# A new step order for a macaron layer (feed-forward, attention, feed-forward) on eight cores

## The edit

Only the text of the list is rewritten; no step is added or dropped, and the code of the steps stays. `constants` goes from behind `up 1 2` to the front, behind `weight 1`; `transpose 0-1` stand together ahead of `weight 2`; `base 0` to `base 2` go further back; `norm 6` goes ahead of `down 1 3 1`, the last part of `down 1`; `values 1 1` goes ahead of `max_rows 0`; `own_rows 0` goes forward to `maxima 3`; the 48 `sums` stand in 27 entries instead of 31. The diff is cut where attention is under way, behind the first `sums`, up to the last steps:

```diff
 ORDER_TEXT = """
-    stats 0-1, norm 0, weight 0, norm 1, half_bias, transpose 0, weight 1, base 0, weight 2, transpose 1,
-    weight 3, up 0 0-1, stats 2, weight 4, up 0 2-3, weight 5, up 0 4-5, norm 2, up 0 6, down 0 0 0, up 0 7,
-    transpose 2, stats 3, base 1, down 0 0 1, norm 3, down 0 1 0-1, stats 4, norm 4, down 0 2 0, transpose 3,
-    weight 6, down 0 2 1, down 0 3 0-1, stats 5, up 1 0, norm 5, transpose 4, weight 7, up 1 1, weight 8,
-    up 1 2, constants, transpose 5, up 1 3-5, qkv 0 0, mask_rows, parts 0 0, qkv 0 1, base 2, up 1 6-7,
-    qkv 0 2, down 1 0 0, parts 0 1, qkv 0 3, down 1 0 1, down 1 1 0-1, down 1 2 0, parts 0 2, stats 6,
-    parts 0 3, down 1 2 1, down 1 3 0-1, base 3, load_keys 0 0, load_queries 0 0, norm 6, stats 7, transpose 6,
-    values 0 0, norm 7, load_queries 0 1, values 0 1, transpose 7, maxima 0 0-2, qkv 1 0-1, load_keys 0 1,
-    maxima 0 3, parts 1 0, values 1 0, parts 1 1, maxima 0 4, qkv 1 2, parts 1 2, maxima 0 5, split_max 0,
-    qkv 1 3, max_rows 0, maxima 1 0-1, parts 1 3, maxima 1 2-3, split_max 1, maxima 1 4, load_keys 1 0,
-    maxima 1 5, maxima 2 0-2, max_rows 1, load_queries 1 0, maxima 2 3, scores 0, maxima 2 4-5, scores 1,
-    maxima 3 0, load_queries 1 1, maxima 3 1, values 1 1, maxima 3 2, sums 0, maxima 3 3, max_rows 2, scores 2,
...
-    down 2 0 1, transpose 9, down 2 1 0-1, up 3 0-4, store 1, up 3 5-6, store 2, up 3 7, down 3 0 0-1,
-    down 3 1 0-1, store 3, base 9
+    stats 0-1, norm 0-1, weight 0-1, constants, transpose 0-1, weight 2, stats 2, weight 3-4, half_bias,
+    up 0 0-2, stats 3, weight 5, up 0 3-5, norm 2, up 0 6-7, norm 3, weight 6, down 0 0 0, transpose 2,
+    down 0 0 1, down 0 1 0, weight 7, down 0 1 1, down 0 2 0-1, base 0, down 0 3 0, stats 4, base 1, norm 4,
+    transpose 3, down 0 3 1, stats 5, transpose 4, up 1 0-1, norm 5, up 1 2, base 2, weight 8, up 1 3-4,
+    mask_rows, transpose 5, up 1 5-6, qkv 0 0, parts 0 0, qkv 0 1, down 1 0 0, up 1 7, parts 0 1, qkv 0 2,
+    parts 0 2, base 3, qkv 0 3, parts 0 3, load_keys 0 0, down 1 0 1, down 1 1 0-1, stats 6, down 1 2 0-1,
+    load_queries 0 0, down 1 3 0, norm 6, down 1 3 1, stats 7, transpose 6, norm 7, values 0 0, load_keys 0 1,
+    values 0 1, transpose 7, load_queries 0 1, maxima 0 0-2, qkv 1 0, parts 1 0, qkv 1 1, maxima 0 3,
+    values 1 0, maxima 0 4, qkv 1 2, maxima 0 5, parts 1 1-2, qkv 1 3, values 1 1, maxima 1 0-1, max_rows 0,
+    maxima 1 2-5, split_max 0, maxima 2 0, parts 1 3, load_keys 1 0, maxima 2 1-2, scores 0, max_rows 1,
+    maxima 2 3, load_queries 1 0, scores 1, maxima 2 4-5, maxima 3 0, scores 2, split_max 1, maxima 3 1,
+    scores 3, load_queries 1 1, maxima 3 2, sums 0-1, maxima 3 3, own_rows 0, max_rows 2, scores 4, maxima 3 4,
...
+    project 2-3, stats 9, up 2 6-7, norm 9, down 2 0 0-1, transpose 9, store 2, down 2 1 0-1, up 3 0-7,
+    down 3 0 0, base 9, down 3 0 1, down 3 1 0-1, store 3
 """
```

More of the change, by code:

```diff
@@ L123 @@
-    maxima 1 5, maxima 2 0-2, max_rows 1, load_queries 1 0, maxima 2 3, scores 0, maxima 2 4-5, scores 1,
-    maxima 3 0, load_queries 1 1, maxima 3 1, values 1 1, maxima 3 2, sums 0, maxima 3 3, max_rows 2, scores 2,
-    load_keys 1 1, maxima 3 4, scores 3, maxima 3 5, scores 4, maxima 4 0-2, sums 1, scores 5, maxima 4 3,
-    sums 2-3, maxima 4 4-5, sums 4, max_rows 3, scores 6, maxima 4 6-8, scores 7, sums 5-6, scores 8,
-    maxima 4 9, scores 9, maxima 4 10-11, scores 10, maxima 4 12, sums 7, divide 0, maxima 4 13, split_max 2,
@@ new lines @@
+    maxima 2 3, load_queries 1 0, scores 1, maxima 2 4-5, maxima 3 0, scores 2, split_max 1, maxima 3 1,
+    scores 3, load_queries 1 1, maxima 3 2, sums 0-1, maxima 3 3, own_rows 0, max_rows 2, scores 4, maxima 3 4,
+    sums 2, maxima 3 5, maxima 4 0, scores 5, load_keys 1 1, split_max 2, maxima 4 1, sums 3, scores 6,
+    maxima 4 2-4, scores 7, sums 4, maxima 4 5-6, sums 5, max_rows 3, sums 6, divide 0, scores 8, maxima 4 7-9,
+    sums 7, maxima 4 10, scores 9, maxima 4 11, scores 10, sums 8, maxima 4 12, divide 1, scores 11,
@@ new lines @@
+    maxima 4 13, sums 9-11, split_max 3, maxima 5 0-1, scores 12, maxima 5 2, max_rows 4, maxima 5 3,
+    scores 13, maxima 5 4-5, scores 14-15, maxima 5 6-8, sums 12, scores 16, maxima 5 9-10, scores 17,
+    maxima 5 11, scores 18, maxima 5 12-13, scores 19, maxima 6 0, split_max 4, sums 13-15, maxima 6 1,
+    scores 20, maxima 6 2-3, sums 16-17, maxima 6 4, max_rows 5, maxima 6 5, scores 21-22, maxima 6 6,
+    split_max 5, maxima 6 7, split_max 6, attention 0 0, sums 18, maxima 6 8, scores 23-24, maxima 6 9-10,
@@ new lines @@
+    sums 19, scores 25, maxima 6 11-13, scores 26, sums 20, maxima 7 0, divide 2, scores 27, maxima 7 1,
+    scores 28, sums 21, divide 3, split_max 7, maxima 7 2, sums 22-23, max_rows 6, scores 29, maxima 7 3,
+    scores 30, maxima 7 4-5, sums 24-25, maxima 7 6, attention 0 1, own_rows 1, scores 31, maxima 7 7,
+    sums 26-27, maxima 7 8-9, scores 32, maxima 7 10, scores 33, project 0, maxima 7 11, scores 34,
+    maxima 7 12-13, scores 35, sums 28-31, scores 36, project 1, divide 4, max_rows 7, scores 37, store 0,
@@ L144 @@
+    scores 38, sums 32-35, stats 8, norm 8, sums 36, divide 5, scores 39-40, sums 37-39, scores 41-42,
+    transpose 8, sums 40-41, scores 43-44, sums 42, divide 6, scores 45, sums 43, attention 1 0, scores 46-47,
+    base 8, up 2 0, sums 44-47, up 2 1, divide 7, up 2 2-3, attention 1 1, up 2 4, store 1, up 2 5,
+    project 2-3, stats 9, up 2 6-7, norm 9, down 2 0 0-1, transpose 9, store 2, down 2 1 0-1, up 3 0-7,
+    down 3 0 0, base 9, down 3 0 1, down 3 1 0-1, store 3
 """
```

## The program it belongs to

```python
x = x + 0.5 * ffn(layernorm(x))                    # x: 4 x 1024 x 256; ffn: 256 -> 1024, gelu, -> 256, with biases
q = concat(split(n @ Wq_sem.T), rope(split(n @ Wq_geo.T)))   # n = layernorm(x), 16 heads of 16
k = concat(split(n @ Wk_sem.T), rope(split(n @ Wk_geo.T)))
a = softmax(where(causal, q @ k.T / 4, -big))      # per head, 1024 x 1024
x = x + merge(a @ split(n @ Wv.T)) @ Wo.T
x = x + 0.5 * ffn(layernorm(x))
```

## Baseline

| what | value |
|---|---|
| time of the kernel, median of 3 runs | 194.95 us (193.3 to 206.83) |
| profiled execution: its own time, its span | 195.0 us, 193.2 us (slowest core; the cores 188.8 to 193.2) |
| PE busy | 168.4 us, 87% |
| PE weight loads busy | 131.6 us, 68% |
| DVE busy | 125.3 us, 65% |
| ACT busy | 98.3 us, 51% |
| POOL busy | 54.5 us, 28% |
| chain that ended last | PE 68%, DVE 13%, ACT 6%, DMA 6%, POOL 3%, issue 3% |

### One profiled run, no edit

How to read it: one execution, slowest core, us unless ns; L and a number is a source line. 1 busy time by engine, 2 the same in 40 slices (tenths; PEclk the granted TensorE clock), 3 DMA queues, 4 the chain that set the end, 5 groups by cost and what they waited for, 6 DMA issues and landing times.

```text
span 193.2 us, 3931 instructions; the slowest of 8 cores (188.8 to 193.2 us)
## 1 busy us (share of the span) xinstructions
PE 168.4 (87%) x1536; PEld 131.6 (68%) x1536; DVE 125.3 (65%) x250; ACT 98.3 (51%) x175; POOL 54.5 (28%) x102
## 2 busy tenths in 40 slices
PE   0228988999999997854999999999999999999994
PEld 0117866997888987643476667556557766899994
DVE  2353699737887626688967997979989332275350
ACT  3133957037838202234064565655846888861750
POOL 1300994165893451017213301010100140014000
PEclk9999999999999999998569999999999999999999
DMA  4899700000059475966417930000000000000101
GB/s 119 183 276 285 232 19 0 3 2 0 5 51 81 133 172 117 169 117 204 123 34 136 179 68 6 0 3 3 3 1 0 6 3 0 3 0 27 31 0 54
DMA packets 11066, 13.77 MB, mean 71 GB/s; under 512 B 1864, under 2 KB 9768, under 8 KB 10856
## 3 DMA queue, kind: packets, MB, share of 16 engines
q1 hardware_dynamic: 9816, 13.03, 28.1%
q0 software_dynamic: 1088, 0.49, 4.9%
q10 hardware_dynamic: 144, 0.00, 0.0%
HBM read 11.08 MB, written 2.88 MB: 72 GB/s over the span
## 4 chain that ended last, share of the span: by engine, by line
PE 68%; DVE 13%; ACT 6%; DMA 6%; POOL 3%; issue 3%; SPq 1%; ACTq 0%; DVEq 0%; POOLq 0%
PE ring L748 18%; PE bank L748 12%; PE pv_ps L929 10%; PE bank L910 9%; PE ring L884 9%; DMA stage<-in_w1t 6%; DVE h L655 3%; PE bank L913 2%; DVE nmax L708 2%; DVE xn L637 2%; ACT h L542 2%; PE ring L888 2%; DVE res L684 1%; ACT g L552 1%; POOL k_parts L461 1%
## 5 line engine op out<-in xcount | busy, mean ns | idle before, releaser
L593 ACT ACTIVATE behind_h<-bank 128x1024 f32<-128x1024 f32 (+3 forms) x48 | 37.1, 810 | 16.6 <-PE bank L913 9.0
L710 DVE TENSOR_REDUCE pmax<-ring 128x1 f32<-128x512 f32 (+1 forms) x56 | 35.9, 685 | 4.6 <-PE ring L884 3.0
L748 PE MATMUL ring<-xt,w 128*128 128x256 f32 (+1 forms) x188 | 36.0, 344 | 0.0
L884 PE MATMUL ring<-k_st,q_st 104*128 104x512 bf16 (+1 forms) x96 | 31.4, 379 | 2.9 <-DVE nmax L708 2.2
L655 DVE TENSOR_TENSOR h<-g,h 128x512 fp32r<-128x512 f32 (+1 forms) x32 | 22.6, 728 | 16.7 <-ACT h L542 16.4
L748 PEld LDWEIGHTS ring<-xt,w 128*128 128x128 f32 x188 | 29.5, 192 | 4.2
L910 PE MATMUL bank<-q_st,k_st 107*128 107x256 bf16 (+3 forms) x192 | 27.1, 251 | 0.0
L552 ACT ACTIVATE g<-ring,b_sb 128x512 f32<-128x512 f32 (+1 forms) x32 | 18.6, 580 | 16.2 <-PE ring L748 13.6
L748 PE MATMUL bank<-w,h 128*128 128x256 f32 x192 | 25.2, 285 | 1.3 <-DVE h L655 1.3
L748 PEld LDWEIGHTS bank<-w,h 128*128 128x128 f32 x192 | 23.6, 189 | 2.4 <-DVE h L655 2.3
L910 PEld LDWEIGHTS bank<-q_st,k_st 107*128 107x128 bf16 x192 | 17.7, 100 | 6.6 <-ACT behind_h L593 2.2
(11 more groups left out here) (90 smaller groups left out, 228.6 us busy)
## 6 DMA issues: line engine op xcount, KB each, us to landing
k_parts_d<-k_parts SPq DMA_DIRECT2D x4, 384.0 KB, 2.7
q_st<-q_parts_d SPq DMA_DIRECT2D x12, 96.0 KB, 3.3
k_st<-k_parts_d SPq DMA_DIRECT2D x2, 576.0 KB, 7.0
x<-in_x SPq DMA_DIRECT2D x4, 256.0 KB, 7.7
stage<-in_w1t SPq DMA_DIRECT2D x4, 256.0 KB, 10.9
stage<-in_w2t SPq DMA_DIRECT2D x2, 512.0 KB, 12.6
q_parts_d<-q_parts SPq DMA_DIRECT2D x4, 192.0 KB, 2.6
k_st<-k_parts_d SPq DMA_DIRECT2D x4, 192.0 KB, 6.2
```

Source lines behind the costliest of these rows:

```text
L593: nc.scalar.activation(probs[u % PROBS_RING][:, :, 0:w], st_ps[u % 2][:, :, 0:w], ACT.Exp, scale=SCALE).then_inc(exp_done, 1)
L710: nc.vector.tensor_reduce(pmax[:, grp, hs, i - 2, piece], src, axis=AX.X, op=ALU.max).then_inc(max_done, 1)
L748: done = nc.tensor.matmul(out, w(pw), acts(pa), start=first and (pw, pa) == PASSES[0], stop=last and n == len(passes) - 1)
L884: last = nc.tensor.matmul(dst, q_st[0:ROWS_S, c, GH * grp + hd, P * (i % 2):P * (i % 2 + 1)], k_st[0:ROWS_S, k0 // CH, GH * grp + hd, k0 % ...
```

## Forecast, written ahead of the run

From about 15 us on TensorE was taken to bound the kernel, so only its idle or lower-clock time could be won. The terms 1.0 + 1.5 + 1.7 + 1.0 - 0.7 = 4.5 us gave 190.4 us from 194.95, range 186.5 to 195.5.

## Measured

The kernel now needs 1.2% less time.

| | before | changed |
|---|---|---|
| median of 20 runs | 195.02 us | 193.53 us |
| ratio of the changed kernel to the one before | | 0.9884 (95% interval 0.9841 to 0.9928) |
| profiled execution: time, span of the slowest core | 195.0 us, 193.2 us | 194.84 us, 193.0 us |
| spans of the eight cores | 188.8 to 193.2 us, median 190.2 | 184.7 to 193.0 us, median 187.0 |
| PE, PEld, DVE, ACT, POOL busy | 168.4, 131.6, 125.3, 98.3, 54.5 us | 168.2, 133.3, 122.7, 99.2, 53.2 us |

What follows compares the result with a forecast made beforehand.

Steps and rivals of the forecast that it cites:

- The end of the first `up`: End of `up 0`: VectorE's subtractions go faster with `base 0`, `base 1` further back and `constants` in GpSimd's idle opening, 1.0 us.
- The earlier `norm 6`: At `transpose 6`: its 1.50 us wait for normed tokens goes, as `norm 6` stands ahead of VectorE's residual of `down 1 3`, 1.5 us.
- `values 1 1` into TensorE's 2.2 us wait for GpSimd at `max_rows 0`: Change of chunk: 1.68 us of matmuls and two maxima fill the wait of `max_rows 0` for GpSimd, 1.7 us.
- The clock: Behind the waits at the change of chunk: 1 us won of 5 us of full clock lost.
- The loss behind the change of chunk: `own_rows 0` ahead of `split_max 2` on GpSimd may make `max_rows 2` wait, and later attention can only lose, 0.7 us off.
- The other way that was named: In attention: TensorE waits for late row maxima and its clock falls again, 200 us; slower by over 2% had chance 0.1.

## Looking back

### Why the direction was right and the size wrong

The prediction summed four gains and one loss to 4.5 us, with the time at 190.4 us in a range of 186.5 to 195.5. Measured were 193.53 us and a gain of 1.16%, 2.3 us. The kernel is one list of steps that eight cores run; times below are of traces, in the mean of the eight cores unless a core is named.

- **The end of the first `up` (VectorE's subtractions go faster when GpSimd does not add the bias beside them), forecast 1.0 us.** Right in mechanism; the size is open. VectorE's subtractions there took 1.17 us each before and 0.79 us after. With GpSimd's two adds of the bias put back alone they took 1.04 us, and the ratio went from 0.9884 to 0.9984. The Trainium skill, "SBUF — State Buffer", section "Who interferes with whom", says that a VectorE instruction with two SBUF inputs contends with a GpSimd instruction that reads SBUF, not with one that only writes it; these numbers agree for the reading adds. The stretch from the first matmul of `up 0` to the end of `down 0` fell from 29.5 to 28.3 us, but over six executions of the old opening it took 29.5 to 30.5 us and over three of the new one 28.3 to 30.1, so some 0.7 us is what can be said. The next layer fell from 29.0 to 28.6 in every one of them. Not foreseen was a price: `stats 2` now makes VectorE wait for tokens ahead of its subtractions. Where they landed at 19.5 us instead of 15.4, TensorE waited 2.5 us, on three cores of eight, and on two of these its clock fell behind the wait. With `stats 2` put behind `up 0 1` that wait fell to 1.2 us at most and the ratio was 0.980 (0.973 to 0.987), though over all four executions of that kernel the median was 0.990 of the time before.
- **The earlier `norm 6` (the normed tokens ready for `transpose 6`), forecast 1.5 us.** The wait went from 1.50 to 0.43 us on the slowest cores, but only a part of that reached the time: from the end of `down 1` to the first `maxima` the median core took 3.5 us instead of 4.5, and two cores took 5.6 to 5.7, as TensorE was there 2.0 and 2.1 us before its stacks had landed. In the mean it was 0.5 us.
- **`values 1 1` into TensorE's 2.2 us wait for GpSimd at `max_rows 0`, forecast 1.7 us: the step that failed.** The filling itself works. In the kernel before with that move alone, TensorE reached the first `maxima` of stage 4 1.6 us sooner. But the kernel took 1.0028 of the time before (0.9989 to 1.0067), and from the end of `down 1` to the end it was only 0.3 us shorter. The loads of the last stacks are issued and land nearly when they did. The wait for them ahead of stage 5 rose from 0.3 to 1.2 us, and on two of eight cores the clock then fell for 3.4 us. The sum credited a wait at its own place without asking which later wait depends on nothing that had become faster; in the kernel before, these stacks had landed only 0.4 us ahead of their use. Moving those loads up as well removed this wait and cost more elsewhere (1.0259; 1.0151 with the loads moved alone), as `scores` then waited 1.4 to 6.1 us for a 6 KB transfer behind them.
- **The clock, forecast 1 us.** In the stretch from the end of `down 1` on, the time at 1.2 GHz fell from 9.9 to 3.5 us, more than was hoped. TensorE's idle time rose from 8.9 to 11.0 us, and the whole stretch was only 0.9 us shorter, of which 0.5 us lie ahead of the first `maxima`. So the term of 1 us was not paid out. The reading that slow matmuls had cost little, since TensorE was going to wait anyway, fits these numbers; no run changed the clock alone.
- **The loss behind the change of chunk, forecast 0.7 us.** New waits came, larger than that, and not by `own_rows 0`, the copy on GpSimd that was feared: no core waited for it. On every core TensorE waits 1.2 to 1.5 us for ScalarE to read the row maxima of stage 1 out of a ring bank, since the new list has the first exponential and the load of its table (1.0 and 1.3 us) ahead of that read. And it waits 1.2 us in the mean for the stacks of stage 5, 0.3 before. The other way that was named, a stage's row maxima late in the midst of attention, did not come about: `scores` never waited for them.

The main cause of the outcome: the gain comes from the first part of the list, up to the end of `down 1`, and the rest of the new list gives nothing, since TensorE's waits there only moved, to the loads of the stacks and to a ring bank. With the first part alone the ratio was 0.9922 (0.988 to 0.9965), with the rest alone 1.0025 (0.9986 to 1.0064). The forecast had put 1.7 + 1.0 - 0.7 = 2.0 of its 4.5 us on the rest. Measured from the end of `down 1` to the end, the kernel before took 120.2 us, 118.8 with the first part alone, 120.4 with the rest alone and 119.3 with both, so the rest costs 0.2 to 0.5 us there, as far as one execution of each can tell.

Not fully settled: the two ratios multiply to 0.9947, which lies a little above the interval of the whole change (0.9841 to 0.9928), though within their own errors. Taken from the medians of all executions under 200 us, the whole change, the first part and the rest are 0.996, 0.996 and 1.003, with the same order and a smaller gain. The start of `up 0`, 11.8 us before and 11.2 after, differs between executions of one list by as much, and why the first part alone makes the unchanged list behind it 0.7 us faster up to stage 4 is open.

### What to carry to other kernels

Before crediting work that fills a wait, name the next thing the engine will wait for and ask whether that comes sooner too: here data loaded by one queue, which issued without a pause from an earlier stage on, did not. Where steps are ordered in one list, a step that waits for a transfer whose landing varies goes behind the work that others need; it is the unlucky core that sets the time. Count idle time and slow time together over all cores, and between points that have the same work ahead of them.

### What the runs showed of the hardware beyond what was expected

- The landing of one load of tokens differed between the cores of one execution by 4 us (VectorE began with them at 15.4 to 19.5 us in the changed kernel), and the lengths of the opening with it (26.2 to 30.6 us).
- Large loads moved ahead of a 6 KB transfer on SyncE made TensorE wait 1.4 to 6.1 us for it, on all eight cores of three kernels.
- SyncE took about 0.5 us to issue each of the query loads (16 partitions), 6.60 us for twelve in a row on one core; from the first of them on it issued with pauses of at most 0.2 us, up to the key loads that TensorE later waited for.
- On one core, with `values 1 1` moved alone, a single wait of TensorE of 2.8 us in the midst of attention was followed by a granted clock of 0.79 over 8 us, after a stretch of 9 us in which it was busy all the time at the full clock.
